# Own slot lists for the first and last blocks, other buffers for the last block's queries, and weight scales spread through the work banks

### What is the reference?

```python
x = x + xattn0(layernorm(x), ctx, mask)   # 16 heads of 32, masked softmax over 77 keys
x = x + ffn0(layernorm(x))                # rows quantised to 8 bits, ternary 512x512 weights, bias
x = x + xattn1(layernorm(x), ctx)         # 16 heads of 64, no mask, output projection
x = x + ffn1(layernorm(x))                # y = real(ifft(fft(x) @ w)) + bias, w complex 512x512
```

### What was edited?

- Indices -1, 0, 1 and 7 to 11 take their fills, units and normalisation steps from lists of their own (OWN_...); 2 to 6 keep the common table, in which the output tiles, pv tiles and two units stand in other slots.
- The matmuls that spread weight scales 2 to 8 over the partitions become fills ("s") in work banks; before, they went into a free part of the scores tile between slots.
- In the common tables unit X 5 is no longer done head by head, the low half of X 6's probabilities goes from GpSimd to VectorE, and the first pair of rows of the first normalisation goes to GpSimd.
- The last block's second-layer queries are written to q0T and to the x1 buffer in place of qc.
- The statistics ahead of the last layer are closed by two tiles, not four, in the last block, and its output is stored tile by tile. The stores of blocks 5 and 6 are issued among those.
- Loads of x, keys, values and tables in the head, and of keys and values in the tail, are issued at other slots; the setup steps of VectorE, ScalarE and GpSimd stand in other slots.

```diff
@@ the common tables (indices 2 to 6)
          [],
-         [],
-         [("Z", "out", 0), ("Z", "out", 1), ("Z", "out", 2)],
-         [("X", "pv", 0), ("X", "pv", 1)],
-         [],
-         [("Z", "out", 3), ("Y", "q", 0), ("Y", "q", 1), ("Y", "q", 2), ("Y", "q", 3)],
+         [("Z", "out", 0)],
+         [("Z", "out", 1), ("X", "pv", 0)],
+         [("X", "pv", 1)],
+         [("Z", "out", 2), ("Z", "out", 3)],
+         [("Y", "q", 0), ("Y", "q", 1), ("Y", "q", 2), ("Y", "q", 3)],
...
-UNITS = [("X", 0), ("X", 1), ("X", 2), ("X", 3), ("X", 4), ("X", 5), None, ("X", 6), ("X", 7), None, ("Y", 0), ("Y", 1), ("Y", 2), ("Y", 3), ("Y", 4), ("Y", 5), ("Y", 6), ("Y", 7)]
+UNITS = [("X", 0), ("X", 1), ("X", 2), ("X", 3), ("X", 4), ("X", 5), ("X", 6), ("X", 7), None, None, ("Y", 0), ("Y", 1), ("Y", 2), ("Y", 3), ("Y", 4), ("Y", 5), ("Y", 6), ("Y", 7)]
...
-HEADWISE = {("X", 0), ("X", 2), ("X", 4), ("X", 5), ("X", 6), ("X", 7), ("Y", 1), ("Y", 3), ("Y", 4), ("Y", 6)}
+HEADWISE = {("X", 0), ("X", 2), ("X", 4), ("X", 6), ("X", 7), ("Y", 1), ("Y", 3), ("Y", 4), ("Y", 6)}
-ROWS_BY_POOL = {(2, 0), (2, 2), (3, 0), (3, 2)}
-LOW_BY_POOL = {("X", 1), ("X", 4), ("X", 5), ("X", 6), ("X", 7), ("Y", 0), ("Y", 1)}
+ROWS_BY_POOL = {(0, 0), (2, 0), (2, 2), (3, 0), (3, 2)}
+LOW_BY_POOL = {("X", 1), ("X", 4), ("X", 5), ("X", 7), ("Y", 0), ("Y", 1)}
@@ the lists of their own
 def fills_of(i, s):
-    out = [u + (i - lag(*u),) for u in (FILLS[s] if i <= LAST else [])]
-    return [u for u in out if there(u[3])]
+    if i in OWN:
+        return OWN_FILLS.get((i, s), [])
+    return [u + (i - lag(*u),) for u in FILLS[s] if there(i - lag(*u))]
...
+OWN = (-1, 0, 1, 7, 8, 9, 10, 11)
+OWN_FILLS = {
+             (-1, 0): [("S", "s", 2, 0), ("S", "s", 3, 0), ("S", "k0", 0, 0), ("S", "k0", 1, 0), ("S", "k0", 2, 0), ("S", "k0", 3, 0)],
...
+             (8, 4): [("Z", "out", 0, 6)],
+             (8, 5): [("Z", "out", 1, 6), ("Z", "out", 2, 6), ("Y", "q", 0, 7), ("Y", "q", 1, 7), ("Z", "out", 3, 6), ("Y", "q", 2, 7)],
+             (8, 6): [("Y", "q", 3, 7)], (8, 10): [("Y", "q", 4, 7)], (8, 12): [("Y", "q", 5, 7), ("Y", "q", 6, 7)],
+             (8, 13): [("Y", "q", 7, 7)], (9, 1): [("Y", "pv", 0, 7), ("Y", "pv", 1, 7)],
+             (9, 2): [("Y", "pv", 2, 7), ("Y", "pv", 3, 7)],
+             (9, 3): [("Y", "pv", 4, 7), ("Y", "pv", 5, 7), ("Y", "pv", 6, 7), ("Y", "pv", 7, 7)],
+             (9, 4): [("Z", "out", 0, 7), ("Z", "out", 1, 7), ("Z", "out", 2, 7), ("Z", "out", 3, 7)],
+             (9, 5): [("Z", "f", 0, 6)], (9, 9): [("Z", "f", 1, 6)], (9, 11): [("Z", "f", 2, 6)],
+             (9, 13): [("Z", "f", 3, 6)], (9, 14): [("Z", "f", 0, 7)], (10, 1): [("Z", "f", 1, 7)],
+             (10, 4): [("Z", "f", 2, 7)], (10, 6): [("Z", "f", 3, 7)]}
...
@@ statistics of the last block by pairs
+def group_width(j, b):
+    return 4 if j == 3 and b < B - 1 else 2
+
+def ends_group(j, n, b):
+    return (n + 1) % group_width(j, b) == 0
...
-        if (stage, what, n) == ("Z", "out", NT - 1):
-            out.append((3, 0, 4, b))
+        if (stage, what) == ("Z", "out") and ends_group(3, n, b):
+            out.append((3, n + 1 - group_width(3, b), group_width(3, b), b))
@@ the last block's queries
+        last_q = k["x1"][:, :, :].rearrange("p t d -> p (t d)").bitcast(F16).rearrange("p (h m s) -> p h m s", h=2, m=ND)
...
+        def query(stage, h, m, b):
+            if stage == "Y" and b == B - 1:
+                return q0T[:, h, m, :] if m < ND else last_q[:, h, m - ND, :]
+            return (qc if stage == "Y" else q0T)[:, h, m, :]
@@ the last stores
+            def store_last(t):
+                sp.wait_ge(bank_free, FILL["Z", "f", t, B - 1] + 1)
+                sp.dma_start(out_v[B - 1][:, t, :], xs(B - 1)[:, t, :]).then_inc(last_stored, 16)
...
+                if (i, s) == (7, 9):
+                    store(4)
...
+                if (i, s) == (10, 4):
+                    store_last(0)
+                if (i, s) == (11, 1):
+                    store(5)
+                if (i, s) == (11, 2):
+                    store_last(1)
+                    store_last(2)
+                    store(6)
+                    store_last(3)
@@ the spread of a scale, on TensorE and VectorE
-                if (i, s) == (-1, 2):
-                    spread("WV0")
...
+            def spread(use):
+                n = use[2]
+                pe.wait_ge(absmax_ready, n + 1)
+                pe.matmul(take(use)[:, 0:P], ones[:, :], diag[:, :], start=True, stop=True).then_inc(bank_full, 1)
...
+                    N = FILL["S", "s", slot, 0]
+                    dve.wait_ge(bank_full, N + 1)
+                    dve.tensor_reduce(a, wb[:, N % WB, 0:P], AX.X, ALU.max).then_inc(bank_free, 1)
+                    dve.wait_ge(bank_free, N + 1)
```

More of the change, by code:

```diff
@@ L85, in fills_of @@
 def fills_of(i, s):
-    out = [u + (i - lag(*u),) for u in (FILLS[s] if i <= LAST else [])]
-    return [u for u in out if there(u[3])]
+    if i in OWN:
+        return OWN_FILLS.get((i, s), [])
+    return [u + (i - lag(*u),) for u in FILLS[s] if there(i - lag(*u))]
 def unit_of(i, s):
[L91 to L98, removed]
[8 rows of a table removed]
-SLOT_FILLS = [fills_of(*g) + [("S", w, n, 0) for w, n in LATE.get(g, [])] for g in SLOTS]
+    if i in OWN:
+        return OWN_UNITS.get((i, s))
+    return UNITS[s] and UNITS[s] + (i if UNITS[s][0] == "X" else i - 1,)
+OWN = (-1, 0, 1, 7, 8, 9, 10, 11)
+OWN_FILLS = {
[45 rows of a table added]
+OWN_UNITS = {(0, 0): ("X", 0, 0), (0, 1): ("X", 1, 0), (0, 3): ("X", 2, 0), (0, 4): ("X", 3, 0), (0, 5): ("X", 4, 0),
[9 rows of a table added]
+OWN_APPLY = {(-1, 10): [(0, 0, 0)], (-1, 14): [(0, 2, 0)], (0, 8): [(1, 0, 0)], (0, 10): [(0, 0, 1)], (0, 11): [(0, 2, 1)],
[4 rows of a table added]
+OWN_LOWER = {(-1, 10): [(0, 0, 0)], (-1, 13): [(0, 2, 0)], (0, 8): [(1, 0, 0)], (0, 10): [(0, 0, 1)], (0, 11): [(0, 2, 1)],
[4 rows of a table added]
+OWN_BIAS = {(0, 10): [(1, 0, 0)], (0, 14): [(1, 2, 0)], (0, 16): [(2, 0, 0)], (1, 9): [(1, 0, 1)], (1, 15): [(1, 2, 1)],
[3 rows of a table added]
+SLOT_FILLS = [fills_of(*g) for g in SLOTS]
 SLOT_UNIT = [unit_of(i, s) for i, s in SLOTS]
@@ L111 @@
 FILL = {u: n for n, u in enumerate(ALL_FILLS)}
-HIGH = {u: n for n, u in enumerate([u for u in ALL_FILLS if u[:2] in (("Y", "q"), ("W", "q"), ("Y", "pv")) or u[0] == "S" and u[1] != "t"])}
+HIGH = {u: n for n, u in enumerate([u for u in ALL_FILLS if u[:2] in (("Y", "q"), ("W", "q"), ("Y", "pv")) or u[0] == "S" and u[1] not in ("t", "s")])}
 ITEM = {e: n for n, e in enumerate([("k0", m) for m in range(ND)] + [("v0", r) for r in range(RC)] + [("k1", m) for m in range(ND1)]
@@ L168, in listed @@
     i, s = SLOTS[g]
-    out = [(j, pair, i - ln_lag(j, pair)) for j, pair in table.get(s, [])]
-    return [e for e in out if there(e[2])]
+    if i in OWN:
+        return (OWN_APPLY if table is APPLY else OWN_LOWER if table is LOWER else OWN_BIAS).get((i, s), [])
+    return [(j, pair, i - ln_lag(j, pair)) for j, pair in table.get(s, []) if there(i - ln_lag(j, pair))]
 def later(table, g):
@@ L561, in turn_rows @@
                 sp.wait_ge(ln_lowered, n + 1)
-                reader = {0: ("Y", "q", ND1 - 1, b - 2), 1: ("X", "f", pair + 1, b - 1), 2: ("W", "q", ND - 1, b + 1), 3: ("Z", "f", pair + 1, b - 1)}[j]
+                reader = {0: ("Y", "q", ND1 - 1, b - 2), 1: ("X", "f", pair + 1, b - 1), 2: ("W", "q", ND - 1, b + 1) if b < B - 1 else ("Y", "q", ND1 - 1, b - 1), 3: ("Z", "f", pair + 1, b - 1)}[j]
                 if reader in FILL:
@@ L665, in _ @@
                     load_half("WK1", wk1_in, 0, a["wk1"], "WK0")
-                if (i, s) == (-1, 11):
-                    load_k(0, 0)
+                if (i, s) == (-1, 10):
                     for e in FIRST_ROWS:
                         turn_rows(*e)
-                    keep_mask()
-                if (i, s) == (-1, 15):
+                    load_k(0, 0)
+                if (i, s) == (-1, 13):
                     load_half("WK1", wk1_in, 1, a["wk1"], "WQ0")
                 if (i, s) == (-1, 16):
+                    load_table(2, nsin_in)
+                    keep_mask()
@@ L674, in _ @@
                     load_v(0, 0)
-                if (i, s) == (0, 2):
-                    load_table(2, nsin_in)
-                if (i, s) == (0, 8):
+                if (i, s) == (0, 6):
+                    load_x(1)
+                if (i, s) == (0, 11):
                     load_half("WV1", wv1_in, 0, a["wv1"], "WK1")
-                if (i, s) == (0, 11):
                     load_half("WV1", wv1_in, 1, a["wv1"])
-                if (i, s) == (0, 15):
+                    load_v(0, 1)
+                    load_k(0, 1)
@@ L682, in _ @@
+                if (i, s) == (0, 16):
+                    load_part("WQ1", wq1_in, 0, a["wq1"], split_count("WV1", 1))
+                if (i, s) == (1, 0):
                     load_output_biases()
-                    load_part("WQ1", wq1_in, 0, a["wq1"], split_count("WV1", 1))
```

(111 more changed lines are left out.)

143 lines of the change are left out of this document (56 added, 87 removed), and 62 rows, old and new, of tables (LATE, OWN_APPLY, OWN_BIAS, OWN_FILLS).

### Where does the old version spend its time?

One profiled execution on the slowest core, in us unless ns is written; L12 is line 12 of the kernel. 1 busy time (PEld: TensorE's weight loads), 2 busy tenths in 40 slices (PEclk: granted clock), 3 DMA queues, 4 the chain that ended last, 5 costly groups with the idle time before them and its releaser, 6 DMA issues.

```text
span 1082.0 us, 18058 instructions
## 1 busy us (share of the span) xinstructions
PE 906.5 (84%) x6236; PEld 501.7 (46%) x6236; DVE 815.7 (75%) x1435; ACT 669.2 (62%) x1936; POOL 568.8 (53%) x584
## 2 busy tenths in 40 slices
PE   1868888686869989997998799889978996897884
PEld 0537764343435544554554455444544554344431
DVE  7977766578997789778977887888789778636632
ACT  2526954285786787677767884877687767307401
POOL 2306656144483577466736665585468456614404
PEclk9989989897989999999999999999999997898796
DMA  9742582867666556748585767666576734613603
GB/s 284 147 132 47 124 148 67 181 125 201 114 109 131 105 111 115 179 80 147 89 193 91 128 127 147 117 116 143 125 118 114 168 74 88 134 28 59 107 30 78
DMA packets 352475, 130.42 MB, mean 121 GB/s; under 512 B 333439, under 2 KB 342592, under 8 KB 349439
## 3 DMA queue, kind: packets, MB, share of 16 engines
q1 hardware_dynamic: 352383, 129.25, 58.4%
HBM read 33.57 MB, written 15.96 MB: 46 GB/s over the span
## 4 chain that ended last, share of the span: by engine, by line
PE 49%; DVE 18%; ACT 10%; DMA 8%; POOL 6%; issue 5%; SPq 3%; ACTq 0%; POOLq 0%; DVEq 0%
PE wb L188 14%; PE wb L189 13%; PE wb L190 13%; ACT pr L919 5%; PE wb L1463 3%; DMA prT<-ph 3%; DMA xT<-xh 3%; DVE xh L1188 3%; ACT xh L944 2%; DVE parts L999 2%; DVE ph L1270 2%; POOL pr L766 2%; SPq L572 1%; PE scores L188 1%; PE scores L190 1%
## 5 line engine op out<-in xcount | busy, mean ns | idle before, releaser
L766 POOL TENSOR_TENSOR pr<-pr,sm 128x616 f32<-128x616 f32 x128 | 175.3, 1370 | 266.8 <-DVE sm L1265 266.2
L919 ACT ACTIVATE pr<-scores,bound,factor 128x77 f32<-128x77 f32 x640 | 255.6, 419 | 8.6 <-ACT bound L913 0.8
L188 PE MATMUL wb<-xT,wq_hl 128*128 128x512 f16 (+1 forms) x400 | 151.9, 380 | 22.4 <-DMA xT<-xh 18.3
L189 PE MATMUL wb<-xT,wq_hl 128*128 128x512 f16 (+1 forms) x400 | 152.0, 380 | 0.0
L190 PE MATMUL wb<-xT,wq_hl 128*128 128x512 f16 (+1 forms) x400 | 151.5, 379 | 0.0
L919 ACT ACTIVATION_READ_ACCUMULATOR pr<-scores,bound,factor 128x1 f32 x640 | 132.6, 207 | 0.0
L932 ACT ACTIVATE ph<-pr 128x618 f16<-128x618 f32 x128 | 93.2, 729 | 61.7 <-POOL pr L766 31.2
L188 PE MATMUL wb<-wo_hl,qc 128*128 128x512 f16 x276 | 104.6, 379 | 5.5 <-DVE qc L1195 4.1
L190 PE MATMUL wb<-wo_hl,qc 128*128 128x512 f16 x276 | 104.6, 379 | 0.0
L189 PE MATMUL wb<-wo_hl,qc 128*128 128x512 f16 x276 | 104.6, 379 | 0.0
L754 POOL TENSOR_SCALAR rstd<-moments 128x2 f32<-128x2 f32 (+1 forms) x48 | 13.9, 290 | 160.2 <-DVE moments L1159 159.0
(11 more groups left out here) (215 smaller groups left out, 2440.1 us busy)
## 6 DMA issues: line engine op xcount, KB each, us to landing
xr<-in_x SPq DMA_DIRECT2D x6, 1024.0 KB, 5.9
out_x<-xr SPq DMA_DIRECT2D x6, 1024.0 KB, 4.9
xr<-in_wk SPq DMA_DIRECT2D x3, 1024.0 KB, 7.1
xr<-in_wq SPq DMA_DIRECT2D x3, 1024.0 KB, 10.1
xr<-in_wv SPq DMA_DIRECT2D x3, 1024.0 KB, 6.5
k1b<-scr_k SPq DMA_DIRECT2D x16, 154.0 KB, 5.3
scr_k<-k1b SPq DMA_DIRECT2D x7, 308.0 KB, 7.0
x<-in_x SPq DMA_DIRECT2D x2, 1024.0 KB, 7.2
```

The source lines that it names most:

```text
L188: pe.matmul(out, lhs(0), rhs(0), start=start, stop=False, **kw)
L189: pe.matmul(out, lhs(0), rhs(1), start=False, stop=False, **kw)
L766: pool.tensor_tensor(v, v, s, ALU.mult).then_inc(probs_ready, 1)
L919: ins = act.activation(pr[U % 3][:, h // 4, cols], sc[:, U % 2, h // 4, cols], ACT.Exp, bias=bound[:, U % 2, h:h + 1], scale=k["factor"][: ...
```

### How fast was the old version?

| what | value |
|---|---|
| median of three runs | 1087.26 us (1085.8 to 1087.66) |
| the profiled execution, its own time | 1083.82 us |
| span of its profile | 1082.0 us |
| granted TensorE clock, mean | 0.947 of full speed |
| TensorE matmuls busy | 906.5 us (84%), 6236 matmuls |
| VectorE busy | 815.7 us (75%) |
| ScalarE busy | 669.2 us (62%) |
| GpSimd busy | 568.8 us (53%) |

### Did it help?

Change in run time: -2.7%.

The changed kernel takes 1056.13 us (median of 4 runs, 1054.01 to 1058.27) beside 1087.22 us for the kernel before: a ratio of 0.9728, 95% interval 0.9697 to 0.9759. The profiled executions span 1052.3 and 1082.0 us, 29.7 us apart.

The account below looks back on a forecast made before the run. The prediction took TensorE to bound the kernel, busy 906.5 of 1082.0 us, with only 175.5 us of idle time to win. Its terms, 11 + 12 + 5 + 2 = 30 us, gave 1057 us, range 1036 to 1083.

Parts of the forecast that it names:

- the head: Start of the kernel: spreads through work banks and earlier x loads and projections were given 11 us.
- the full blocks: Steady blocks: one unit fewer by head on ScalarE and other places for units and outputs, about 2 us in five blocks.
- The forecast's way to slower: Steady order makes each of five full blocks wait 5 us more, head gains nothing: 1100 us; chance of slower 0.14.
- The spreads of the weight scales: Head: sent through work banks, they can stand between other fills; TensorE waited 24.9 us for four scale matmuls.
- its two terms: Tail: 12 us for pair statistics with block 6's held-back last projection, and 5 us for the last queries' own buffers.
- the statistics in pairs: Tail: they let the first pair go ahead; 12 us together with block 6's held-back projection.
- the held-back projection of block 6: Tail: it fills the gap at the 11.5 us transpose wait; 12 us together with the statistics by pairs.
- own buffers of the last queries: First tail stretch, 11.4 us short of full: they let that projection run beside block 6's output, 5 us.
- The waits of the tail's scores for exponentials: Tail: these 15.2 us mostly stay, since few fills stand between the last scores.
- two late stores of a megabyte: Tail: they give back the about 2 us that stores by tile win.

### Why the total came out as forecast, and its parts did not

The forecast was 1057 us and the kernel takes 1056.13. The reading that TensorE's idle time is all there is to win held: the matmuls take 904.6 us beside 906.5, and the 29.7 us between the two spans are almost all idle time that was removed. The split of the 30 us was wrong in every part, and that the sum is right within 1 us is luck: the head was forecast 6.4 us too high, the tail 3.5 too high and the full blocks 9.6 too low.

**The main cause: the new common tables of the full blocks.** The forecast gave two microseconds for the five blocks under the common tables (order of the slots and division of the work among the engines). The traces show 516.0 us before and 504.4 after, 11.6 us. With all of the common tables put back, and the new lists of head and tail kept, the kernel took 1080.87 us beside 1056.13: 24.7 of the 31 us were gone. Of the 26.0 us between the two profiles 13.8 lie in the four inner blocks (414.7 us beside 400.9) and 5.6 in block 2, where the new head meets tables that it wasn't laid out for; the rest lies in head and tail, where the division works too. The term was mis-sized: it gave ScalarE's relief and the new places of units and tiles 2 us together, without a look at what TensorE waits for in a full block. The places are what counts: with the old division alone the inner blocks took 403.8 us (400.9 to 402.9 in four kernels with the new tables), with the old slots alone 419.9.

**Where in a block the time is won.** It is at the pv tiles, which wait for transposed probabilities: 9.8 us in four blocks before, 1.7 after. From the first scores of the second attention to the end of its query tiles the four blocks took 54.7 us before and 48.5 after. There the pv tiles of the first attention wait for the probabilities of its last two units, the ones that now come one slot earlier. With these two units early, six kernels with other parts old or new took 48.5 to 48.8 us and waited for nothing there, and the four with them late 54.7 to 72.3; so that this wait follows the slot of the two units is shown. From the end of the next block's query tiles to its first scores it was 30.3 us before and 21.6 after; that stretch was short, 21.1 to 24.0 us, in every kernel in which the units or the output tiles had moved, and 29.4 to 30.3 with both in the old order. What brings those probabilities earlier was not isolated. Against this, the part of the block up to the second attention's first scores takes 6.9 us more.

**What does not carry it.** TensorE also waited 11.6 us in four blocks, 2.9 in each, for the transposed rows that the next block's first query projection needs, and after the change 4.3 us. That is no gain: from the last reader of the rows' buffer to that projection the four blocks took 29.9 us before and 29.4 after, with the same matmuls between, and 29.3 to 31.5 with parts of the tables put back. The transposes of the rows are issued when that reader is done, and the projection started some 7 us later in both kernels; the shorter wait is made up by 8.8 us of waits for VectorE and ScalarE (2.7 before) in the same stretch.

**Units and fills are one move.** With the two units alone put back the kernel took 1095.12 us, with the output tiles alone put back 1107.25 us, both above the kernel before (1085.21 us beside them). When the units come early, an output tile of 5.3 us has to stand between the sixth and the seventh: without it the seventh waited 4.7 us for the exponentials that free its scores bank. When the tiles come early and the units late, the last pv tile of the first attention waited 3.7 us in each block for its probabilities. The forecast's way to slower, a steady order that costs each full block 5 us more, was thus a real one: it is what either half does by itself (108.9 and 111.0 us for an inner block on average, 103.0 before).

**The head: 11 us forecast, 4.6 seen.** Some 2 us of the 4.6 are matmuls that moved across the cut into block 2's stretch. The spreads of the weight scales were expected to wait less in work banks; all spreads together wait 35.0 us beside 24.9. A spread that needs VectorE's maxima holds up the keys queued behind it, wherever its result goes: the keys' weights were written by 22.5 us, but the first keys start at 32.8 us, behind a spread that waited 16.0 us (24.8 us in the kernel before, where the spreads of scales 2 and 3 stood behind them). The Trainium skill, "TensorE: Matmul & The Clock Gate", Part 2, says the same: the matmuls stay in program order, only weight loads are pulled ahead. This trace agrees. What the head won by its end went with the division among engines: with that division as before, the head ended at 307.6 and 306.9 us in two kernels, as before the change (307.5), and with the new one at 302.2 to 305.4 us in seven. The new lists of the head alone show no gain in these profiles.

**The division among engines: worth some 10 us, not where it was looked for.** Unit X 5 no longer done by heads, and the first pair of rows made by GpSimd, take 30 us off ScalarE. With the old division the kernel took 1066.29 us beside 1056.13 (6 us by the two ratios, whose intervals overlap, and 12 by the profiled spans); some 4 us of that lie in the tail, 2 to 5 in the head, and only 1 to 3 in the inner blocks. The parts of the division were not tested one by one.

**The tail: 17 us forecast for its two terms, 13.5 seen.** The 11.5 us wait for the last transposed rows fell to 0.5 as forecast, but not by the statistics in pairs: with four tiles again the kernel took 1058.38 us beside 1056.13, ratios of 0.9720 and 0.9728 to the kernel before, since GpSimd's order puts the first pair's rows behind the second pair's statistics. It is the held-back projection of block 6, 10.5 us of matmuls, that covers the wait; put back, the wait was 10.9 us and the time 1062.35 us. The net is some 6 us and not 12 (5.5 in the traces): the same matmuls had covered a wait at the last pv tiles, which now stands open with 5.1 us. The wait had a second price: with the projection put back, the matmuls behind it started 0.43 us apart at a granted clock of 0.50 and not 0.22 at 1.00, 2.5 us for the first tile. The Trainium skill gives the same spacings in "TensorE: Matmul & The Clock Gate", Part 1: 426.7 ns at 1.2 GHz and 215.7 ns at 2.4 GHz for 512 columns.

The own buffers of the last queries, 5 us in the forecast, won nothing: with the queries in their usual buffer the kernel took 1055.72 us. The forecast had taken a shortfall of 11.4 us between 891 and 918 us for one that these buffers remove; the waits in that stretch were 8.0 us of scores for exponentials and 3.3 us of pv tiles for transposed probabilities, and no wait over 1.5 us stood at the output and query tiles in either trace. The waits of the tail's scores for exponentials, 15.2 us, were forecast to stay for the most part; they fell to 8.4. The rest of the tail's gain, the 6.4 us from 156.4 to 150.0 that block 7 needs from its first scores of one attention to those of the other, is in part the division among engines (153.8 us with the old one); the remainder was not isolated.

The two late stores of a megabyte show no harm: from the end of the last matmul to the end the profile has 4.7 us after and 5.2 before. No kernel was run without them.

### What carries over to other kernels?

In a statically ordered kernel near its matmul bound, compare the time between the same two matmuls before and after, and not only the waits: here a wait of 2.9 us in each block fell to 1.1 and its stretch of 7.5 us stayed, because other waits moved in. Read one steady block first and multiply by the blocks: 2.8 us in each of four blocks were worth as much as the one wait of 11.5 us at the end. Test an order as a whole: units and the fills between them undone one by one cost 39 and 51 us, and neither number is a gain of the change. And work moved into a gap leaves the gap that it filled: look up what it covered where it stood, since the net here was half of the wait removed.

### What did the runs show of the hardware that was not expected?

A short wait of TensorE can cost more than itself. With the old slots and the new division, the first query projection waited 3.3 to 4.2 us in each of five blocks, and its 12 matmuls then took 4.1 to 5.3 us; with waits of about 1.1 us in the kernel after they took 2.75 us each time. With waits of 2.8 to 3.0 us, one of five took longer in the kernel before (4.4 us) and four of five with all of the common tables put back (4.1 to 4.4 us). The length of the wait alone does not decide it: ahead of block 2 a wait of 3.3 us in the kernel before was followed by 2.75 us, and one of 2.35 us in the kernel after by 4.3 us. In the kernel with the units alone put back:

```profile
721.88 0.58 PE L262 MATMUL wb<-xT,wq_hl 128*128 128x512 f16 x1 [3.60 <-DMA xT<-xh]
722.26 0.63 PE L263 MATMUL wb<-xT,wq_hl 128*128 128x512 f16 x1
...
725.22 0.38 PE L264 MATMUL wb<-xT,wq_hl 128*128 128x512 f16 x1
725.43 0.38 PE L262 MATMUL wb<-xT,wq_hl 128*128 128x512 f16 x1
```

The starts are 0.38 to 0.43 us apart at first and 0.21 at the end of the same tile; the granted clock is 0.50, the level of 1.2 GHz, up to 725.20 us and 1.00 behind it. That kernel's mean granted clock is 0.929, the kernel after's 0.952, and its matmuls are busy 926.2 us beside 904.6 for the same work.
